# Retention layer with a gated output: the final projection's two column halves issued one after the other instead of interleaved

### Which function is being tuned?

```python
def reference(x, wq, wk, wv, wg, wo, rhs):      # x: (8, 2048, 1024) f32
    xn = layernorm(x)
    # retention with 8 heads: q, k, v, g = xn @ wq, wk, wv, wg; rotary; decay mask
    ...
    out = silu(g) * out                         # (8, 2048, 2048)
    s = out @ wo                                # wo: (2048, 1024)
    # int8-quantized product
    acc = q_lhs @ q_rhs                         # (8, 2048, 1024) @ (1024, 1024)
    ffn = acc * lhs_scale * rhs_scale
    return x + s * silu(ffn)
```

### Which lines change?

In the output stage the 32 projection matmuls of a token tile were one operation: for each of the 16 chunks of z, half 0 and then half 1 of the output columns. Now they are two operations of 16 matmuls: all chunks for half 0, then all chunks for half 1. The second stands, in program order, behind VectorE's multiply and GpSimd's add of half 0. Both operations name b_psG as what they write.

```diff
@@ -1115,8 +1115,25 @@
                 scale=st2[:, 32 + i:33 + i]))(),
                 reads=[b_fin[hf], b_st2],
                 writes=(b_qd4 + b_kd4 + [bg2] if i < 2 else [bg2]))
-        p.op(T, em_womm(), reads=[b_wo] + b_z, writes=[b_psG])
+        def em_womm_hf(i=i, go=go):
+            def f(hf):
+                def g(t):
+                    ins = None
+                    for c in range(16):
+                        ztens = z1 if c < 8 else z2
+                        zc = (c % 8) * S + 128 * i
+                        ins = t.matmul(
+                            ps_g[:, go + 512 * hf:go + 512 * hf + 512],
+                            ztens[:, zc:zc + 128],
+                            wo_b[:, 1024 * c + 512 * hf:
+                                 1024 * c + 512 * hf + 512],
+                            start=(c == 0), stop=(c == 15))
+                    return ins
+                return g
+            return f
+        _wo = em_womm_hf()
         for hf in range(2):
+            p.op(T, _wo(hf), reads=[b_wo] + b_z, writes=[b_psG])
             p.op(V, (lambda hf=hf, go=go, sl3=sl3: lambda v: v.tensor_mul(
                 fin[:, 512 * hf:512 * hf + 512],
                 ps_g[:, go + 512 * hf:go + 512 * hf + 512],
```

### Where does the old version spend its time?

How to read it: one execution, slowest core, us unless ns; L and a number is a source line. 1 busy time by engine, 2 the same in 40 slices (tenths; PEclk the granted TensorE clock), 3 DMA queues, 4 the chain that set the end, 5 groups by cost and what they waited for, 6 DMA issues and landing times.

```text
span 1383.3 us, 15527 instructions; the slowest of 8 cores (1353.4 to 1383.3 us)
## 1 busy us (share of the span) xinstructions
PE 826.3 (60%) x4720; PEld 480.6 (35%) x4768; DVE 720.4 (52%) x1541; ACT 364.0 (26%) x598; POOL 88.9 (6%) x105
## 2 busy tenths in 40 slices
PE   0111485687586567436744684358445845499997
PEld 0000352462372254125412442245224513244443
DVE  2777414413525685567556755676567555322221
ACT  0222222332331322123222322223123313222221
POOL 1000001000000100000000000000000001122222
PEclk9999997596697579657965796569667965599999
DMA  6511004102311610330033012301140114323232
GB/s 115 117 61 61 16 1 52 26 1 22 55 62 28 125 32 16 46 61 18 30 44 63 16 31 40 67 16 31 29 79 16 31 16 61 46 76 108 91 107 92
DMA packets 52658, 69.33 MB, mean 50 GB/s; under 512 B 19424, under 2 KB 35936, under 8 KB 52576
## 3 DMA queue, kind: packets, MB, share of 16 engines
q0 software_dynamic: 38608, 26.32, 14.4%
q1 hardware_dynamic: 13968, 42.01, 9.7%
HBM read 86.25 MB, written 8.39 MB: 68 GB/s over the span
## 4 chain that ended last, share of the span: by engine, by line
PE 45%; DVE 29%; issue 13%; ACT 10%; DMA 2%; DVEq 1%; ACTq 0%; POOL 0%; SPq 0%; POOLq 0%
PE psG L1076 8%; DVE arena L561 7%; PE psB L766 5%; PE psX L766 5%; DVE arena L557 4%; PE psX L739 4%; PE psB L739 3%; PE psX L713 3%; PE psG L886 2%; ACT arena L774 2%; PE psB L713 2%; PE psA L1097 2%; PE psB L1097 2%; DVE arena L867 2%; PE psX L777 2%
## 5 line engine op out<-in xcount | busy, mean ns | idle before, releaser
L886 PE MATMUL psG<-arena 128*128 128x257 bf16 x320 | 85.3, 392 | 163.4 <-ACT arena L872 157.2
L561 DVE TENSOR_TENSOR arena<-arena 128x1024 f16<-128x1024 f16 x192 | 132.9, 692 | 20.7 <-DVE arena L557 0.9
L784 DVE TENSOR_TENSOR arena<-arena 128x512 bf16<-128x512 bf16 x64 | 27.1, 424 | 198.4 <-ACT arena L774 198.4
L1076 PE MATMUL psG<-arena 128*128 128x512 bf16 x504 | 112.5, 379 | 0.4
L886 PEld LDWEIGHTS psG<-arena 128*128 128x128 bf16 x320 | 33.0, 120 | 216.2 <-issue 208.7
L478 PE MATMUL psT<-arena 128*128 128x128 bf16 x128 | 16.2, 306 | 145.7 <-DVE arena L472 130.3
L766 PE MATMUL psX<-arena 128*128 128x512 bf16 x248 | 77.3, 467 | 27.7 <-DVE arena L787 27.3
L557 DVE TENSOR_SCALAR arena<-arena 128x1024 f16<-128x1024 f16 x192 | 82.6, 430 | 20.7 <-DVE arena L615 0.5
L777 PE MATMUL psX<-arena 128*128 128x512 bf16 x64 | 27.8, 435 | 101.9 <-ACT arena L774 54.1
L766 PE MATMUL psB<-arena 128*128 128x512 bf16 x248 | 80.4, 475 | 0.6 <-issue 0.2
L713 PE MATMUL psX<-arena 128*128 128x256 bf16 x512 | 78.8, 320 | 0.0
(11 more groups left out here) (124 smaller groups left out, 1401.0 us busy)
## 6 DMA issues: line engine op xcount, KB each, us to landing
arena<-x_tm SPq DMA_DIRECT2D x48, 512.0 KB, 4.3
arena<-rhsT SPq DMA_DIRECT2D x16, 512.0 KB, 3.5
out<-arena SPq DMA_DIRECT2D x32, 256.0 KB, 2.8
arena<-wv POOLq DMA_DIRECT2D x8, 512.0 KB, 9.5
arena<-wg POOLq DMA_DIRECT2D x8, 512.0 KB, 6.1
arena<-aba POOLq DMA_DIRECT2D x8, 512.0 KB, 8.0
arena<-abb POOLq DMA_DIRECT2D x8, 512.0 KB, 5.1
arena<-wo POOLq DMA_DIRECT2D x16, 256.0 KB, 3.8
```

Source lines behind the costliest of these rows:

```text
L561: p.op(V, (lambda bsrc=bsrc, th=th: lambda v: v.tensor_add(bwh[:, 0:1024], bsrc[:, 0:1024], th[:, 0:1024]))(), reads=bx + ([buf_] if first ...
L886: gI=gI, rJ=rJ: lambda t: t.matmul(ps_g[:, 512 * ii:512 * ii + 257], scsb[:, sso + 128 * ii:sso + 128 * ii + 128], vr[:, VRS * Jt:VRS * Jt ...
L1076: ins = t.matmul(ps_g[:, go + 512 * hf:go + 512 * hf + 512], ztens[:, zc:zc + 128], wo_b[:, 1024 * c + 512 * hf:1024 * c + 512 * hf + 512] ...
```

### What were the times without the change?

| | before |
|---|---|
| time, median of 3 | 1388.21 us (1384.17 to 1388.75) |
| the profiled execution's own time | 1385.07 us |
| its span (slowest core) | 1383.3 us |
| spans of the 8 cores | 1353.4 to 1383.3 us |
| TensorE busy | 826.3 us, 60% |
| VectorE busy | 720.4 us, 52% |
| ScalarE busy | 364.0 us, 26% |
| GpSimd busy | 88.9 us, 6% |
| TensorE in 1220 to 1260 us (output stage) | 39.84 of 40 us |

### Faster or slower?

New time over old: 1.014, so slower.

| | before | after |
|---|---|---|
| time, median of 10 runs | 1386.47 us | 1404.86 us |
| ratio to before, 95% interval | | 1.014 (1.0115 to 1.0165) |
| span of the profiled execution, slowest core | 1383.3 us | 1400.7 us |
| first psG matmul of the output stage to the end of the last | 162.5 us | 182.3 us |
| from there to the end of the span | 9.0 us | 7.7 us |

The account below looks back on a forecast made before the run. TensorE was taken to bound the output stage: bubbles of 1.29 us in 16 tiles, 20.6 us, less 1.26 us given back at the end, net +19.3 us on 1388.2, gave 1407 us, 1400 to 1413 in 8 of 10 cases.

Parts of the forecast that it names:

- That TensorE bounds the stage: Output stage: TensorE is the bound, busy 39.79 of 40 us, one token tile every 10.36 us.
- That the wait is new in its place and not new in kind: Between projection halves: half 1 waits for VectorE's read of half 0; before, the wait fell behind 16 matmuls and was free.
- The size of the bubble: Between the projection halves of each tile: TensorE waits 1.29 us, times 16 tiles 20.6 us.
- the way back to TensorE: After VectorE's multiply of half 0: about 0.2 us until TensorE has seen it and loaded weights.
- That the multiply's length is in the bubble in full: Between the projection halves: VectorE's one multiply of half 0 counts with 0.69 us in each tile's bubble.
- That the gate isn't the last to come: Before VectorE's multiply: the SiLU ends 2.1 us after the projection began, while half 0 lasts 3.45 us, so no rival.
- The gain at the end: Last chain of the kernel: half 0 is multiplied, added and sent while half 1 runs, giving back one add's 1.26 us.
- The sum: Whole kernel: net +19.3 us on 1388.2, so 1407 us.
- The strongest way to no slowdown: Between projection halves: last half 0 matmuls drain while VectorE reads, no bubble, 1387 us; chance of within 0.3% 0.05.
- A clock that falls for the bubbles: TensorE in the output stage: a falling clock would push past 1413 us; held unlikely with TensorE about 89% busy.

### Why was the prediction right?

The main cause, outright: the projection's second half of 16 matmuls writes a PSUM tensor that is tracked as one buffer, and VectorE's multiply of the first half was put between the two. TensorE, which sets the pace of this stage, stood idle 16 times for 1.08 us, and each tile took 11.60 us instead of 10.36. With each half tracked as its own buffer and nothing else altered, the period was 10.36 us again and the ratio to the kernel before 0.9988 (0.9958 to 1.0018).

Point by point:

- **That TensorE bounds the stage.** Right. Before the change it was busy 39.79 of 40 us, so any idle time put into it shows in full: 16 x 1.24 = 19.8 us, which is what the stage grew by (162.5 to 182.3 us).
- **That the wait is new in its place and not new in kind.** Right. The kernel before also waited for the multiplies before it wrote psG again, but behind the 16 matmuls of the next tile's other product. With both multiplies left behind both matmul operations the ratio was 1.0022 (0.9994 to 1.005), with the same order of columns and the same shared buffer. The position of the reader in program order is what costs.
- **The size of the bubble.** Forecast were 0.24 us to VectorE's start, 0.69 for the multiply, 0.20 back to TensorE and 0.16 for the lost overlap of its pipeline, 1.29 together. Measured were 0.23 + 0.70 + 0.14 + 0.16 = 1.23, and 1.24 by the period. The term that was too large is the way back to TensorE, which no row had priced: 0.14 us and not 0.20. The first weight load starts 0.10 us behind the multiply's end, and the waiting matmul 0.04 us behind the start of that load. Sixteen times 0.05 is 0.8 us.
- **That the multiply's length is in the bubble in full.** Right. Done twice, it made the tile's period 12.40 us and the ratio 1.0224 (1.0195 to 1.0254), 0.80 us per tile more than one multiply.
- **That the gate isn't the last to come.** Right: each of the 32 multiplies of psG was released by TensorE's matmuls and none by ScalarE, which makes the gate.
- **The gain at the end.** Forecast 1.26 us, measured 1.3 (9.0 to 7.7 us from the last matmul to the end of the span). Only the last tile can give it, since in every other tile the stores and adds lie beside TensorE's work.
- **The sum.** Forecast +19.3 us net. The traces give 19.8 - 1.3 = 18.5, the medians 18.4 and the ratio 19.4, with 3.5 us to either side; that the last one meets the forecast to 0.1 us is luck, and the bubble's size alone put it 0.8 us too high. The median of 1404.86 us lies 2.1 us under the forecast 1407, mostly since the kernel before measured 1386.5 us in the larger set of runs and not 1388.2; the 0.8 us make the rest, with the forecast's rounding.
- **The strongest way to no slowdown** was that the last half 0 matmuls still drain while VectorE reads, so that no bubble opens. It did not come: VectorE starts 0.23 us after the last of them ends, and TensorE starts nothing until 0.14 us behind VectorE's end.
- **A clock that falls for the bubbles.** Held unlikely, and it did not fall: the granted clock was 1.00 in every stretch of the stage between 1220 and 1370 us, with TensorE busy 36.75, 35.67 and 36.75 us in the stretches of 40, and still 1.00 at 32.48 busy us with the multiply doubled; that is its upper level, 2.4 GHz. The Trainium skill, page "TensorE: Matmul & The Clock Gate", section "A second HAM failure mode: psum-queue depth-cycling", tells of short idles between groups of matmuls that made the clock swing between its levels. Here 1.08 and 1.88 us idles once per tile did not do so. With the change on every second tile the loss was half (9.8 of 19.8 us in the stage), with 10.36 us for the tiles between, which also speaks against any cost beyond the bubbles.

### What carries over to other kernels?

Before splitting an operation so that a consumer can start sooner, look at what the tracking calls one buffer: if the producer's second part writes under the same name, the consumer's read is a stop between the parts, and on the engine that sets the pace it costs its own length plus the hand-over both ways and the refill of the producer's pipeline (here 0.69 + 0.55 us). Give each part its own buffer with the split, or don't split. And a consumer that starts earlier is worth something only where it lies on the path: here in the last tile of 16, 1.3 us, and nothing in the others.

### What did the runs show of the hardware?

A dependent TensorE-VectorE-TensorE exchange on one matmul's result cost 0.55 us beside VectorE's own work, by the period (1.24 - 0.69): 0.23 us from the last matmul's end to VectorE's start, 0.14 back, and 0.16 for the first matmul through the empty pipeline, 0.53 by the rounded pieces. TensorE's idle time was the same wherever it occurred: 17.3 us in 16 places with the change on all tiles, 8.6 us in 8 with the change on every second one, 1.08 us each. VectorE's multiply took 0.69 us whether or not TensorE was writing another half of psG at the time (with own buffers, at 1345.03 us, in the midst of the matmuls; with the shared buffer, while TensorE stood). Two of them that need not wait for each other took 1.29 us together. Two that write the same place, where the helper makes the second wait for the first, took 1.49, with 0.10 us between them.
